# Preparing a second phase's first operands inside the first phase's last batch

**Profiler page.** The page is one execution under the profiler, slowest core; times in us unless marked ns, Lnnn a source line. Parts: engine busy times, 40 slices in busy tenths (PEclk is TensorE's granted clock), DMA queues, the critical chain, the costliest instruction groups (busy, mean ns, idle before and its releaser), DMA issues.

```text
span 2441.4 us, 59893 instructions
## 1 busy us (share of the span) xinstructions
PE 2367.9 (97%) x19446; PEld 2148.5 (88%) x19446; DVE 1828.4 (75%) x4551; ACT 1421.6 (58%) x3190; POOL 925.8 (38%) x957
## 2 busy tenths in 40 slices
PE   6999999999999999998899999999999999999998
PEld 5888888888888888876799999999999999999998
DVE  5777777777777777766668878778687786977767
ACT  4888888888888888888333333333333333333232
POOL 2223322232233321320445546454454545454444
PEclk9999999999999999999899999999999999999999
DMA  5466556555665565445301002010020100201000
GB/s 156 112 152 161 141 134 159 125 125 131 152 161 140 135 160 132 114 112 139 116 18 44 27 18 69 8 52 26 17 69 0 60 26 17 64 5 60 28 1 27
DMA packets 123598, 207.14 MB, mean 85 GB/s; under 512 B 18416, under 2 KB 63984, under 8 KB 123376
## 3 DMA queue, kind: packets, MB, share of 16 engines
q1 hardware_dynamic: 123376, 204.28, 31.7%
HBM read 78.39 MB, written 25.17 MB: 42 GB/s over the span
## 4 chain that ended last, share of the span: by engine, by line
PE 45%; DVE 3%; issue 3%; POOL 1%; ACT 0%; DVEq 0%; POOLq 0%; ACTq 0%
PE b_ps_rows L978 22%; PE b_ps_mixed L1011 11%; PE b_ps_u L965 8%; PE b_ps_t L995 2%; PE b_ps_t L951 1%; DVE b_z L1146 1%; PE b_ps_u L970 1%; DVE b_h_lo L1152 1%; POOL b_at_diag L881 1%; DVE b_bn_m L1224 0%; DVE b_mixed L1217 0%; POOL b_rows L895 0%; POOL b_rstd_x L859 0%; DVE b_at L1204 0%; ACT b_at L1089 0%
## 5 line engine op out<-in xcount | busy, mean ns | idle before, releaser
L501 ACT ACTIVATE a_probs<-a_probs,a_neg_max 128x512 f32<-128x512 f32 x768 | 552.9, 721 | 78.3 <-DVE a_neg_max L615 75.3
L379 PE MATMUL a_ps_probs_t<-a_ident,a_probs 128*128 128x128 f32 x3072 | 462.7, 273 | 4.3 <-ACT a_probs_t L494 1.8
L379 PEld LDWEIGHTS a_ps_probs_t<-a_ident,a_probs 128*128 128x128 f32 x3072 | 379.7, 141 | 82.3 <-DVE a_probs_t L624 5.8
L895 POOL TENSOR_TENSOR b_rows<-b_full,b_rows 128x384 fp32r<-128x384 f32 x256 | 279.3, 1091 | 351.9 <-ACT b_rows L1082 351.9
L978 PE MATMUL b_ps_rows<-b_w_hi,b_h_lo 128*128 128x384 f32 x1152 | 401.3, 348 | 0.0
L494 ACT ACTIVATE a_probs_t<-a_ps_probs_t 128x512 f32<-128x512 f32 x592 | 351.0, 593 | 82.4 <-PE a_ps_probs_t L379 77.6
L978 PE MATMUL b_ps_rows<-b_w_hi,b_h_hi 128*128 128x384 f32 x1152 | 387.5, 336 | 0.0
L978 PE MATMUL b_ps_rows<-b_w_lo,b_h_hi 128*128 128x384 f32 x1152 | 387.3, 336 | 0.0
L368 PE MATMUL a_ps_scores<-a_stack 128*128 128x512 f32 x768 | 340.4, 443 | 13.3 <-DMA a_stack<-a_qk_src 11.4
L615 DVE CUSTOM_DVE_ANT_0 a_probs<-a_ps_scores,a_neg_adj_odd 128x512 f32<-128x512 f32 x384 | 261.5, 686 | 120.9 <-PE a_ps_scores L368 110.4
L615 DVE CUSTOM_DVE_ANT_0 a_probs<-a_ps_scores,neg_adj_or_x 128x512 f32<-128x512 f32 x384 | 262.3, 686 | 109.7 <-PE a_ps_scores L368 104.7
(11 more groups left out here) (139 smaller groups left out, 4759.8 us busy)
## 6 DMA issues: line engine op xcount, KB each, us to landing
a_stack<-a_qk_src SPq DMA_DIRECT2D x768, 128.0 KB, 2.6
adj_or_delta<-in_adj_dram SPq DMA_DIRECT2D x16, 1024.0 KB, 8.3
x_or_own<-in_x_dram SPq DMA_DIRECT2D x16, 768.0 KB, 4.6
a_x_res<-in_x_dram SPq DMA_DIRECT2D x16, 768.0 KB, 4.6
x_dram<-a_x SPq DMA_DIRECT2D x64, 192.0 KB, 2.2
out_dram<-z_or_y SPq DMA_DIRECT2D x64, 192.0 KB, 2.2
b_adj_even<-in_adj_dram SPq DMA_DIRECT2D x8, 1024.0 KB, 5.1
b_adj_odd<-in_adj_dram SPq DMA_DIRECT2D x8, 1024.0 KB, 7.3
```

The lines of the kernel that those rows point to most:

```text
L379: last = nc.tensor.transpose(ps_probs_t[u % 2][:, cols(k)], probs[:, u % 4, cols(k)], ident[:, :])
L501: act.activation(probs[:, n % 4, :], probs[:, n % 4, :], ACT.Exp, scale=-1.0, bias=neg_max[:, n:n + 1], accum_out=row_sum[:, par, r, h:h + ...
L895: pool.tensor_tensor(rows[:, m, 1, r, :], full[:, k % 4, :], rows[:, m, 0, r, :].bitcast(F32), ALU.subtract).then_inc(rows_lo, 1)
```

**Old kernel.**

- median of 3 runs: 2443.32 us (2442.21 to 2447.52)
- profiled execution: 2443.11 us, span 2441.4 us
- TensorE matmul busy: 2367.9 us (97%)
- VectorE (DVE) busy: 1828.4 us (75%)
- ScalarE (ACT) busy: 1421.6 us (58%)
- GpSimd (POOL) busy: 925.8 us (38%)
- TensorE busy, 1120 to 1140 us: 15.04 of 20 us, granted clock 0.91
- TensorE busy, 1140 to 1180 us: 26.22 of 40 us, granted clock 0.87
- TensorE busy, 1180 to 1260 us: 79.80 of 80 us, granted clock 0.98

**Task.**

```
h = relu(layernorm(x)); x = x + attention(h, adj)     # 12 heads of 32, masked where adj <= 0
h = relu(layernorm(x)); x = x + convolution(h, adj)   # 2 layers, each:
    a    = softmax(h h^T / sqrt(384)) * adj, rows normalised
    ctx  = upper(a) (h Wl^T + bl) + diag(a) (h Ws^T + bs) + lower(a) (h Wr^T + br)
    h    = relu(layernorm(ctx) * gain + shift)
```

**Patch.** The split weight buffers, the feature buffers, the identity, the masks and the exponent constant become shared by both phases (`HandOver`). In attention's last batch the load of the convolution's first weights and input moves ahead of the stack transfers; nine `transpose_chunk`s with their `chunk_hi` and `chunk_lo`, both on VectorE, and the normalisation, transposes and splits of the first input are placed at steps of that batch. The convolution's prologue goes; its semaphores are raised by hand. The second layer's weights, the biases and the other constants are loaded in another order, with the wait for the first layer's biases ahead of VectorE's first step and that for the rest at step 1. The four trailing outputs use three PSUM banks, and two of their four residual adds move from GpSimd to VectorE. The instruction blocks of the two phases stay as they are.

```diff
-        V_BANK, OUT_BANK = [2, 0, 1, 2], 2
+        V_BANK, OUT_BANK, LAST_OUT_BANK = [2, 0, 1, 2], [2, 2, 2, 2], [2, 0, 1, 2]
+        NEXT_STATS_STEPS, NEXT_AGGR_STEPS = [4, 4, 8, 11], [11, 13, 16, 16]
+        CHUNK_STEPS = [16, 17, 18, 20, 22, 23, 25, 26, 27]
+        NEXT_Z_STEPS, NEXT_HT_STEPS = [21, 24, 24, 30], [30, 34, 37]
...
+                if cur and not nxt:                       # sync, now at the start of the body
+                    sp.wait_ge(ht_mm, NB * C)
+                    sp.wait_ge(neg_ready, NB)
+                    sp.wait_ge(shifted, b * UN)
+                    for r in range(R):
+                        sp.dma_start(next_x[:, r, 0:D], x1_v[0][:, r]).then_inc(hand_over.x1_loaded, 16)
+                    for w, tile in zip(next_matrices, next_raw):
+                        sp.dma_start(tile, w.rearrange("(c p) n -> p c n", p=P)).then_inc(hand_over.weights_in, 16)
...
-                    for r in range(R):                    # gpsimd, residual adds
+                    for r in range(0, R, 1 if cur else 2):
...
+            def transpose_chunk(k):
+                m, ch = CHUNKS[k]
+                if k == 0:
+                    pe.wait_ge(hand_over.weights_in, 16 * 3)
+                    pe.wait_ge(qk_lo, NB * 2 * G)
+                    pe.wait_ge(out_scaled, NB * R - R)
+                if k >= 3:
+                    pe.wait_ge(wt_lo, k - 2)
+                for o in range(C):
+                    last = nc.tensor.transpose(ps_mm[k % 3][:, cols(o)], next_raw[m][:, o, cols(ch)], ident[:, :])
+                last.then_inc(wt_mm, 1)
...
+                    elif cur:                             # tensor, after the other work of step n
+                        if n in CHUNK_STEPS:
+                            transpose_chunk(CHUNK_STEPS.index(n))
+                        if n in NEXT_HT_STEPS:
+                            ch = NEXT_HT_STEPS.index(n)
+                            if ch == 0:
+                                pe.wait_ge(z_ready, NB * R + R)
+                                pe.wait_ge(wt_lo, len(CHUNKS))
+                            transpose_h(NB, ch)
...
+            def chunk_hi(k):                              # vector
+                m, ch = CHUNKS[k]
+                dve.wait_ge(wt_mm, k + 1)
+                nc.vector.tensor_copy(w_hi[:, m, ch, :], ps_mm[k % 3][:, 0:D]).then_inc(wt_hi, 1)
+            def chunk_lo(k):
+                m, ch = CHUNKS[k]
+                dve.wait_ge(wt_hi, k + 1)
+                nc.vector.tensor_tensor(w_lo[:, m, ch, :], ps_mm[k % 3][:, 0:D], w_hi[:, m, ch, :].bitcast(F32),
+                                        ALU.subtract).then_inc(wt_lo, 1)
...
+                        if not cur and r % 2:
+                            if r == 1:
+                                dve.wait_ge(x_res_in, b * 16)
+                            dve.wait_ge(out_scaled, b * R - R + r + 1)
+                            nc.vector.tensor_tensor(x1_sb[:, r], x1_sb[:, r], x_res[:, r], ALU.add
+                                                    ).then_inc(x1_added_by_dve, 1)
...
+                    elif cur:                             # vector, ahead of the shift of unit n
+                        for r in range(R):
+                            if n == NEXT_STATS_STEPS[r]:
+                                stats(NB, r, True)
+                        for r in range(R):
+                            if n == NEXT_AGGR_STEPS[r]:
+                                aggregate(NB, r)
+                            if n == NEXT_Z_STEPS[r]:
+                                normalise(NB, r, True)
+                        if n - 2 in CHUNK_STEPS:
+                            chunk_lo(CHUNK_STEPS.index(n - 2))
+                        if n - 1 in CHUNK_STEPS:
+                            chunk_hi(CHUNK_STEPS.index(n - 1))
+                        if n - 2 in NEXT_HT_STEPS:
+                            split_h(NB, NEXT_HT_STEPS.index(n - 2))
...
-            for n in range(SECOND):                       # convolution, tensor
-                transpose_chunk(n)
-            for c in range(C):
-                features(0, c, first=True)
-            pe.wait_ge(wt_lo, SECOND)
+            pe.sem_inc(ht_mm, C)
...
             load_adj(0, 0)                                # convolution, sync
+            for m, v in enumerate((bl, br, bs)):
+                sp.dma_start(bias[:, 0, m, :], v[0].partition_broadcast(P)).then_inc(bias_in, 16)
+            for m, w in enumerate((wl, wr, ws)):
+                sp.dma_start(raw[m], w[L - 1].rearrange("(c p) n -> p c n", p=P)).then_inc(weights_in[m], 16)
+            for r in range(R):
+                load_x1(1, 1, r)
...
-            for r in range(R):                            # convolution, vector
-                stats_of_x(0, 0, r)
-            moments_of_x(0, 0)
-            for n in range(SECOND):
-                if n == 2:
-                    for r in range(R):
-                        scale_x(0, 0, r)
-                chunk_lo(n)
-            for c in range(C):
-                split_features(0, 0, c)
-            dve.wait_ge(consts_in, 16 * (3 * L + 4))
+            for done, count in ((stats_x, R), (aggr_x, R), (z_ready, R), (h_lo_ready, C)):
+                dve.sem_inc(done, count)
+            dve.wait_ge(bias_in, 16 * 3)
             walk(dve, pair)
```

More of the change, by code:

```diff
@@ L41, in __init__ @@
         self.neg_adj_or_x1 = ctx.enter_context(nc.sbuf_tensor("neg_adj_or_x1", [P, R, N], F32))
+        C = D // P
+        self.w_hi = ctx.enter_context(nc.sbuf_tensor("w_hi", [P, 3, C, D], F32R))
+        self.w_lo = ctx.enter_context(nc.sbuf_tensor("w_lo", [P, 3, C, D], F32R))
+        self.h_hi = ctx.enter_context(nc.sbuf_tensor("h_hi", [P, C, N], F32R))
+        self.h_lo = ctx.enter_context(nc.sbuf_tensor("h_lo", [P, C, N], F32R))
+        self.ident = ctx.enter_context(nc.sbuf_tensor("ident", [P, P], F32))
+        self.masks = ctx.enter_context(nc.sbuf_tensor("masks", [P, 2, P], F32))
+        self.minus_half = ctx.enter_context(nc.sbuf_tensor("minus_half", [P, R], F32))
         self.weights_in = ctx.enter_context(nc.semaphore("weights_handed_over"))
@@ L82, in sem @@
             return ctx.enter_context(nc.semaphore(name))
-        w_hi = sb("a_w_hi", [P, 3, C, D], F32R)
-        w_lo = sb("a_w_lo", [P, 3, C, D], F32R)
+        w_hi, w_lo = hand_over.w_hi, hand_over.w_lo
         w_part = [w_hi, w_lo]
@@ L90, in attention_phase @@
         neg_beta = sb("a_neg_beta", [P, 1])
-        minus_half = sb("a_minus_half", [P, R])
-        ident = sb("a_ident", [P, P])
+        minus_half, ident, masks = hand_over.minus_half, hand_over.ident, hand_over.masks
         x_norm = hand_over.x_or_own
@@ L100, in attention_phase @@
         z = hand_over.z_or_y
-        h_hi = sb("a_h_hi", [P, C, N], F32R)
-        h_lo = sb("a_h_lo", [P, C, N], F32R)
+        h_hi, h_lo = hand_over.h_hi, hand_over.h_lo
         h_part = [h_hi, h_lo]
@@ L147, in attention_phase @@
         x1_added, x1_free = sem("a_x1_added"), sem("a_x1_free")
+        x1_added_by_dve, masks_made = sem("a_x1_added_by_dve"), sem("a_masks_made")
+        wt_mm, wt_hi, wt_lo = sem("a_wt_mm"), sem("a_wt_hi"), sem("a_wt_lo")
         DVE_UNITS = [2, 9, 11, 14, 16, 31, 32, 33, 35, 37, 42]
@@ L180, in attention_phase @@
         T_LAG, PV_LAG = 3, 7
-        V_BANK, OUT_BANK = [2, 0, 1, 2], 2
+        V_BANK, OUT_BANK, LAST_OUT_BANK = [2, 0, 1, 2], [2, 2, 2, 2], [2, 0, 1, 2]
+        NEXT_STATS_STEPS, NEXT_AGGR_STEPS = [4, 4, 8, 11], [11, 13, 16, 16]
+        CHUNK_STEPS = [16, 17, 18, 20, 22, 23, 25, 26, 27]
+        NEXT_Z_STEPS, NEXT_HT_STEPS = [21, 24, 24, 30], [30, 34, 37]
+        CHUNKS = [(m, c) for m in range(3) for c in range(C)]
+        next_raw = hand_over.raw_matrices(D)
+        next_x = hand_over.neg_adj_or_x1
         def walk(eng, body):
@@ L237, in body @@
                     for r in range(R):
-                        sp.wait_ge(x1_added, b * R - R + r + 1)
+                        if not cur and r % 2:
+                            sp.wait_ge(x1_added_by_dve, r // 2 + 1)
+                        else:
+                            sp.wait_ge(x1_added, b * R - R + (r + 1 if cur else r // 2 + 1))
                         sp.sem_inc(settled_sp, 1)
@@ L246, in body @@
                     sp.dma_start(adj_raw[:, :, :], adj_v[c]).then_inc(adj_in, 16)
[L247 to L254, removed]
-                    for r in range(R):
-                        sp.dma_start(hand_over.neg_adj_or_x1[:, r, 0:D], x1_v[0][:, r]
-                                     ).then_inc(hand_over.x1_loaded, 16)
                 if cur:
@@ L281, in _, with make_masks, inverse_deviation @@
             pool.wait_ge(half_ready, 1)
-            def prepare(c, par, first):
+            def make_masks():
+                pool.memset(masks[:, :, :], 1.0).then_inc(masks_made, 1)
+                pool.wait_ge(masks_made, 1)
```

(93 more changed lines are left out.)

25 lines of the change are left out of this document (4 added, 21 removed).

**Estimate beforehand.** The prediction took the handover as the limit: 11.9 us of preparation with little else running before the convolution's first similarity. Terms 11.5 - 2 + 2 - 2 gave 9.5 us gained, so 2434 us, range 2428.5 to 2439.

**Effect.** The edit hardly moved the run time (-0.44%).

The changed kernel took 2434.07 us (median of five runs, 2431.84 to 2437.05), the kernel before 2444.13 us beside it; the ratio is 0.9956, 95% interval 0.9945 to 0.9968. The change makes the kernel about 10 us faster. The profiled execution is one of 2434.07 us, with a span of 2432.3 us against 2441.4.

The account below looks back on a forecast made before the run.

Parts of the forecast that it names:

- The start of the convolution: Attention's handover to the convolution: with preparation moved into attention's last batch, similarities start almost at once, about 11.5 us gained.
- What the start gives back: Convolution's first steps: VectorE waits for three late biases, partly hidden by TensorE's two projection banks; 2 us of stall.
- The tail: Attention's trailing outputs: three banks and adds shared between VectorE and GpSimd finish about 2 us earlier.
- The last batch: Attention's last batch: earlier loads save time, but added preparation costs 5.5 us, so it ends 2 us later.
- The early loads alone: Attention's last batch: loads ahead of the stack groups remove a 2.5 us TensorE wait and about 1 us slow clock.
- the added work: Attention's last batch: VectorE's piece operations and normalisations, with feature splits and 6 us of transposes, expected to cost 5.5 us.
- The other side: In-order VectorE delays shifted scores: batch loses 12 us or more, bias wait 6 us, about 2448 us; slower given 0.04.
- The sum: Whole kernel: start, give-back, tail and last batch together, 11.5 - 2 + 2 - 2 = 9.5 us gained.

**Why the prediction came out, and which steps missed.**

**The cause.** The kernel is about 10 us faster mainly because preparing nine weight pieces and the first input left the head of the convolution, where little else ran, for attention's last batch, where most of it fits between other work. With that preparation put back at the head alone, the stretch from the convolution's first transfer to its second pair's load took 105.14 us, and 95.16 us with the preparation left out altogether: 10 us on the path. In attention's last batch the same work costs 3.84 us (that batch with its tail took 85.61 us with it and 81.77 without). Net that is 6.2 us; loading the convolution's first operands earlier gave 2.7 us and the new tail 1.1 us. These add up to 10.0 and not to the 9.3 us of the traces, as the head put back took 0.77 us longer than the one in the kernel before (12.67 against 11.90).

**The start of the convolution: 11.5 us forecast, 11.44 measured.** The first similarity came 0.46 us after the first transfer instead of 11.90 us.

**What the start gives back: 2 us forecast, 2.26 measured; the wait for the biases sets it, with a second limit close beneath.** The prediction had VectorE wait for three late biases and put all of the loss down to that, at 2 us of stall for TensorE. The wait came, and later than forecast: the last bias took 7.5 us to land and not 6.1, so VectorE's first step came 8.98 us after the first transfer. From that step to the second pair's load it was 86.12 us. With the preparation left out it was 86.09, and with the old tail (one PSUM bank, four adds on GpSimd) put back 86.11, from these rows, the first of the one kernel and the others of the other:

```profile
1175.80 0.69 DVE L1214 TENSOR_SCALAR_CACHE_REDUCE adj_or_delta<-b_u 128x512 f32<-128x512 f32 x1 [11.56 <-DMA b_bias<-in_L_gnn_bs_dram]
```

```profile
1177.78 0.69 DVE L1231 TENSOR_SCALAR_CACHE_REDUCE adj_or_delta<-b_u 128x512 f32<-128x512 f32 x1 [12.63 <-DMA b_bias<-in_L_gnn_bs_dram]
...
1182.43 0.44 PE L1047 MATMUL b_ps_rows<-w_hi,h_lo 128*128 128x384 f32 x1 [1.50 <-DVE b_full L1262]
...
1263.89 0.37 SPq L889 DMA_DIRECT2D b_adj_even<-in_adj_dram  x1
```

So VectorE's start set the time, and the 2 us were about right. Yet TensorE stood still for 0.76 us only, since it was late too. The step that the prediction lacks is TensorE's clock: the similarities themselves ran slower than before. The windows of the changed kernel from its first similarity on, in threes of us (window, length, busy us and count for PE, PEld, DVE, ACT, POOL, granted clock, DMA share, GB/s):

```profile
1170.87:1173.87 3.00, 3.00 (x7) 2.44 (x8) 0.00 (x0) 0.00 (x0) 0.00 (x0) 0.50 0.72 216
1173.87:1176.87 3.00, 3.00 (x10) 2.72 (x10) 0.00 (x0) 0.60 (x1) 0.00 (x0) 0.53 0.82 239
1176.87:1179.87 3.00, 3.00 (x27) 2.96 (x26) 0.48 (x1) 0.60 (x1) 0.00 (x0) 1.00 0.97 337
```

and of the kernel before:

```profile
1179.90:1182.90 3.00, 3.00 (x9) 2.44 (x10) 0.00 (x0) 0.00 (x0) 0.00 (x0) 0.67 1.04 358
1182.90:1185.90 3.00, 3.00 (x17) 2.87 (x17) 0.69 (x2) 1.00 (x2) 0.00 (x0) 0.76 0.96 340
1185.90:1188.90 3.00, 3.00 (x25) 3.00 (x24) 2.76 (x9) 2.44 (x7) 0.00 (x0) 1.00 0.14 51
```

After the change TensorE comes out of a 5.78 us wait straight into the similarities and runs them at 1.2 GHz for nearly 6 us; before, transposes had come first, the first four similarities ran at a granted clock of 1.00, and the stretch at 0.50 behind them was shorter, 3.30 us. From first similarity to first projection that is 9.0 us against 7.9. The Trainium skill, "TensorE: Matmul & The Clock Gate", section "What's actually happening", names two states of this clock, 1.2 and 2.4 GHz; the windows agree, 0.50 and 1.00 with a mixture where a change falls inside.

The two delays overlap and are not added up. With the old tail put back the clock was back sooner (0.70 in the second such window, 0.53 in the changed kernel) and the stretch from first similarity to first projection took 8.52 us, but TensorE then waited 1.50 us for VectorE, and from the first transfer to the second pair's load it took 95.29 us, no less than the 95.10 of the changed kernel. With the biases loaded early, in the last batch of attention (one run), the stretch was 9.16 us and that way took 94.19 us, 0.91 less: there the slow similarities set the time. So half a microsecond less of slow similarities gained nothing there, and earlier biases alone gained 0.9 of the 2.26 us.

**The tail: 2 us forecast, 1.12 measured.** The term was mis-sized: the prediction gave no price for VectorE's adds. The timeline of the changed kernel's tail:

```profile
1164.56 0.99 POOL L346 TENSOR_TENSOR a_x<-a_x,a_x_res 128x384 f32<-128x384 f32 x1 [46.60 <-DVE a_x L662]
1165.05 0.92 DVE L671 TENSOR_TENSOR a_x<-a_x,a_x_res 128x384 f32<-128x384 f32 x1
1165.65 2.75 SPq L267 DMA_DIRECT2D x_dram<-a_x  x4
1165.89 1.01 DVE L662 TENSOR_TENSOR a_x<-a_ps_mm,a_inv_sum 128x384 f32<-128x384 f32 x2
1166.52 0.99 POOL L346 TENSOR_TENSOR a_x<-a_x,a_x_res 128x384 f32<-128x384 f32 x1 [0.96 <-DVE a_x L662]
1166.93 0.99 DVE L671 TENSOR_TENSOR a_x<-a_x,a_x_res 128x384 f32<-128x384 f32 x1
```

Both VectorE adds begin inside a GpSimd add and end 0.42 and 0.41 us after it; they look like operations that are held until GpSimd ends. The scalings of the same size, which read PSUM, take 1.01 us for two, partly beside GpSimd's adds. A scaling alone took 0.56 us in the kernel with the old tail, so the two adds of 0.92 and 0.99 us lost some 0.8 us (an estimate from these rows), about what is missing from the forecast. The Trainium skill, "SBUF — State Buffer", section "SBUF: two separate sides", says that a VectorE operation with two SBUF inputs and a GpSimd operation that reads SBUF lock one port pair for a whole instruction, and the other blocks; these rows agree, and no run took the overlap away. With the old tail put back the kernel took 1.47 us longer from the last score to the convolution's first transfer.

**The last batch: 2 us longer forecast, 1.00 measured up to its last score.** Both directions held, both sizes were high. The early loads alone bring the last score 2.71 us forward, against 3.5 forecast; the added work costs 3.87 us there, against 5.5. Why it costs less than VectorE's gaps suggested: the windows of the first 31 intervals between scores, of before, of the changed kernel, and of the kernel with the preparation put back (one fence each):

```profile
1082.27:1129.80 47.53, 42.07 (x431) 33.59 (x428) 28.36 (x74) 37.03 (x90) 4.07 (x4) 0.96 0.62 167
```

```profile
1084.80:1137.34 52.54, 46.31 (x462) 36.78 (x459) 40.11 (x105) 39.06 (x93) 5.36 (x6) 0.97 0.62 161
```

```profile
1085.03:1133.12 48.09, 40.82 (x432) 32.41 (x428) 28.36 (x74) 37.02 (x91) 4.07 (x4) 1.00 0.67 176
```

VectorE's busy time grows by 11.75 us and the stretch by 4.45 against the kernel with the preparation put back, so over half of the added work filled idle time. The waits of TensorE in the changed kernel from 1084 to 1172 us, its last batch and tail, name what the scores wait for now (us in total, times, longest): VectorE's shift, 1.2 us. The only wait left for a stack transfer is one of 0.4 us.

```profile
PE a_ps_ctx L439 <- ACT a_probs_t L552: 2.5, 5, 0.7
PE a_ps_mm L368 <- issue: 2.1, 1, 2.1
PE a_ps_scores L412 <- DVE a_neg_max L714: 1.2, 4, 0.4
```

**The other side.** The batch losing 12 us or more to VectorE, with a bias wait grown to 6 us, did not happen: the batch lost 3.84 us to the work, and TensorE waited 0.76 us on the biases.

**The sum.** Forecast 9.5 us: 11.5 - 2 + 2 - 2. Measured in the two traces: 11.44 - 2.26 + 1.12 - 1.00 = 9.30 us. The total hit in part by luck: the overrated tail (0.9 us) and the overrated cost of the batch (1.0 us) nearly cancel, and the start's loss came out near its forecast with a slow clock in it that the prediction did not have.

**What to carry to other kernels.**

Work at the head of a phase, where one chain runs alone, can be moved into the last round of the phase ahead, which has the slots of a next round that never comes; what it costs there can be less than its busy time: here 3.8 us, where it took 10 us at the head and VectorE was busy for 11.75 us more. Price the move in both places, and look for the transfers that must come earlier for it: here the earlier loads alone freed a wait worth 2.7 us. What follows a head that is removed may meet two limits at once. Here the first similarities, behind a 5.78 us wait, ran at the slow clock, and the biases landed late; each delay hid part of the other: half a microsecond less of the one gained nothing, and loading the biases earlier gained 0.9 of 2.26 us.

**What was not expected.**

The two ends of the trace moved by over 2 us each, and nearly cancelled. The last batch began 2.53 us later after the change, and the time from the second pair's load to the end was 2.33 us shorter. In the six other traces of this study the batch began at 1081.31 to 1085.03 us and the rest took 1167.48 to 1169.12 us, with kernels that are nearly alike there. The kernel with the old tail put back runs the same instructions as the changed one in both stretches, and its batch began 3.49 us earlier and its rest took 2.12 us longer. So shifts of this size come without a change, from one execution to the next. One source shows: at the exit of the convolution's loop TensorE stands still for 2.70 us before and 2.97 us after with nothing but "issue" named, and the granted clock in the 10 us around its end was 0.66 in the one trace and 1.00 in the other. Windows of the kernel before:

```profile
2275.00:2280.00 5.00, 2.44 (x6) 1.96 (x6) 2.61 (x7) 0.00 (x0) 0.86 (x1) 0.66 0.03 7
2280.00:2285.00 5.00, 5.00 (x25) 4.74 (x24) 1.88 (x5) 1.89 (x4) 0.00 (x0) 0.66 0.00 0
```

and of the changed kernel at the same place:

```profile
2268.00:2273.00 5.00, 2.22 (x10) 1.92 (x11) 2.55 (x7) 0.29 (x1) 0.86 (x1) 1.00 0.04 8
2273.00:2278.00 5.00, 5.00 (x38) 4.96 (x37) 4.19 (x12) 3.23 (x8) 0.00 (x0) 1.00 0.01 2
```

After nearly the same wait the clock fell in one execution and not in the other. The trace with the preparation left out shows no such wait there at all (0.2 us at most). For a change of 10 us, shifts of over 2 us are a quarter of its size, and a reason to compare stages rather than two spans.
